# Aggregation of a graph network layer in two 64x128 array tiles, one per graph

### What does this kernel compute?

```python
hi_t = einsum('bid,de->bie', h, W1_w[:HID])[:, :, None, :] + einsum('bijd,de->bije', dep_emb, W1_w[HID:]) + W1_b
hj_t = einsum('bjd,de->bje', h, W2_w[:HID])[:, None, :, :] + einsum('bijd,de->bije', dep_emb, W2_w[HID:]) + W2_b
relevance = sum(hi_t * hj_t, axis=-1)
A = softmax(where(adj != 0, relevance, -1e9), axis=2)
h_syn = relu(einsum('bij,bjd->bid', A, h) @ gcn_w + gcn_b)
x = layernorm(x + h_syn @ Wo_w + Wo_b)
```

### What does the change do?

The probabilities are turned into a compact `probT` of 64 columns per tile, by one transpose of all 128 partitions for the blocks that stay in their quadrant and four that cross between quadrants, where there were eight. The aggregation makes one matmul per graph instead of one per tile: rows 0 to 63 of the array for the first graph, rows 64 to 127 for the second, each graph with a PSUM bank of its own (feature chunks 0 and 1 side by side in `wide[0]` or `wide[1]`, chunk 2 in a half of `wide[2]` or of `ps_score`). Relu and h_lo are taken per graph and bank, four operations a group instead of three. The last of the four out tiles is multiplied behind the aggregation instead of ahead of it, and h_hi and h_lo have two buffers for that. To make room, `onehot` of the other path lies over `y`. In the first group the aggregation waits for all three yT copies at once.

```diff
-        PB = Q * (S // B)
+        PB = 1 + Q
+        AGG = 2 * H
+        HALF = T * S
+        agg_pair = [wide[h] for h in range(H)]
+        agg_last = [wide[K - 1][:, 0:HALF], ps_score[:, HALF:2 * HALF]]
+        by_graph = lambda m: m.rearrange("p c (t h i) -> p h c t i", h=H, i=S)
...
             def h_high(i, o):
-                for c in range(K):
-                    act.wait_ge(agg_done, K * group(i, o) + c + 1)
-                    act.activation(h_hi[:, c, :], wide[c][:, :], ACT.Relu).then_inc(h_hi_ready, 1)
+                h_hi = h_hi2[:, o % 2]
+                g = group(i, o)
+                for h in range(H):
+                    act.wait_ge(agg_done, AGG * g + h + 1)
+                    act.activation(by_graph(h_hi[:, 0:2, :])[:, h],
+                                   agg_pair[h][:, :].rearrange("p (c t i) -> p c t i", c=2, t=T),
+                                   ACT.Relu).then_inc(h_hi_ready, 1)
+                for h in range(H):
+                    act.wait_ge(agg_done, AGG * g + H + h + 1)
+                    act.activation(by_graph(h_hi[:, 2:3, :])[:, h].squeeze(1),
+                                   agg_last[h].rearrange("p (t i) -> p t i", t=T),
+                                   ACT.Relu).then_inc(h_hi_ready, 1)
...
+                dve.transpose(probT[:, :, :].rearrange("p t i -> p (t i)"),
+                              prob[:, :, :].rearrange("p t j -> p (t j)")).then_inc(probT_ready, 1)
+                dve.wait_ge(probT_ready, PB * g + 1)
                 for q in range(Q):
-                    for n in range(S // B):
-                        first = q * B // S * S + n * B
-                        dve.transpose(probT[first:first + B, :, quadrant(q)],
-                                      prob[quadrant(q), :, n * B:(n + 1) * B]).then_inc(probT_ready, 1)
+                    other = q ^ 1
+                    dve.transpose(probT[quadrant(other), :, q % H * B:(q % H + 1) * B],
+                                  prob[quadrant(q), :, other % H * B:(other % H + 1) * B]
+                                  ).then_inc(probT_ready, 1)
...
                     if before:
-                        for t in range(T - 1):
+                        for t in range(T - 2):
                             add_residual(i, o - 1, t)
-                    h_low(i, o, 0)
+                    for h in range(H):
+                        h_low_pair(i, o, h)
+                    for h in range(H):
+                        h_low_last(i, o, h)
                     if before:
-                        add_residual(i, o - 1, T - 1)
-                    for c in range(1, K):
-                        h_low(i, o, c)
+                        for t in range(T - 2, T):
+                            add_residual(i, o - 1, t)
...
                 if o == 0:
-                    pe.wait_ge(zeroed, 4)
+                    pe.wait_ge(yT_ready, 2 * K)
                 for c in range(K):
-                    if o == 0:
-                        pe.wait_ge(yT_ready, K + c + 1)
                     for t in range(T):
-                        mm = pe.matmul(wide[c][:, t * P:(t + 1) * P], xw[:, t, c * P:(c + 1) * P],
-                                       probT[:, t, :], start=True, stop=True)
-                    mm.then_inc(agg_done, 1)
+                        for h in range(H):
+                            graph = slice(h * S, (h + 1) * S)
+                            into = (agg_pair[h][:, c * HALF:(c + 1) * HALF] if c < 2 else agg_last[h])
+                            mm = pe.matmul(into[:, t * S:(t + 1) * S], xw[graph, t, c * P:(c + 1) * P],
+                                           probT[graph, t, :], start=True, stop=True)
+                            if c >= 1 and t == T - 1:
+                                mm.then_inc(agg_done, 1)
...
                 scores(i, o)
                 if o >= 1:
-                    out_product(i, o - 1)
+                    out_product(i, o - 1, range(T - 1))
                 else:
                     y_product(i, 1)
                 aggregate(i, o)
+                if o >= 1:
+                    out_product(i, o - 1, (T - 1,))
```

More of the change, by code:

```diff
@@ L136, in build @@
         inv_sum = sb("inv_sum", [P, 2, T])
-        probT = sb("probT", [P, T, P])
-        h_hi = sb("h_hi", [P, K, GW], F32R)
-        h_lo = sb("h_lo", [P, K, GW], F32R)
+        probT = sb("probT", [P, T, S])
+        h_hi2 = sb("h_hi", [P, 2, K, GW], F32R)
+        h_lo2 = sb("h_lo", [P, 2, K, GW], F32R)
         y = sb("y", [P, 2, T, D])
@@ L159, in build @@
         q_all = sb("q_all", [P, S, NT])
-        onehot = sb("onehot", [P, S, NT])
+        onehot = y[:, :, :, :].rearrange("p s t d -> p (s t d)")[:, 0:S * NT].rearrange("p (s n) -> p s n", n=NT)
         type_iota = sb("type_iota", [P, NT])
@@ L519, in _ @@
             edge_test(1)
-            act.wait_ge(zeroed, 4)
+            act.wait_ge(zeroed, 3)
             act.wait_ge(uwc_ready, 2 * K)
@@ L543, in w_low @@
             def w_low():
-                dve.wait_ge(zeroed, 4)
+                dve.wait_ge(zeroed, 3)
                 dve.wait_ge(uwc_ready, 2 * K + 1)
@@ L650, in turn_probs @@
                 if o >= 1:
-                    dve.wait_ge(agg_done, K * g)
-                else:
-                    dve.wait_ge(zeroed, 4)
+                    dve.wait_ge(agg_done, AGG * g)
+                dve.transpose(probT[:, :, :].rearrange("p t i -> p (t i)"),
+                              prob[:, :, :].rearrange("p t j -> p (t j)")).then_inc(probT_ready, 1)
+                dve.wait_ge(probT_ready, PB * g + 1)
                 for q in range(Q):
-                    for n in range(S // B):
-                        first = q * B // S * S + n * B
-                        dve.transpose(probT[first:first + B, :, quadrant(q)],
-                                      prob[quadrant(q), :, n * B:(n + 1) * B]).then_inc(probT_ready, 1)
+                    other = q ^ 1
+                    dve.transpose(probT[quadrant(other), :, q % H * B:(q % H + 1) * B],
+                                  prob[quadrant(q), :, other % H * B:(other % H + 1) * B]
+                                  ).then_inc(probT_ready, 1)
             def score_offsets(i, o):
@@ L761, in last_group, with h_low_pair, h_low_last @@
                 normalise(T - 1)
[L763 to L767, removed]
-                                         op1=ALU.subtract).then_inc(h_lo_ready, 1)
+            def h_low_pair(i, o, h):
+                h_hi, h_lo = h_hi2[:, o % 2], h_lo2[:, o % 2]
+                dve.wait_ge(h_hi_ready, AGG * group(i, o) + h + 1)
+                dve.scalar_tensor_tensor(out=by_graph(h_lo[:, 0:2, :])[:, h],
+                                         in0=agg_pair[h][:, :].rearrange("p (c t i) -> p c t i", c=2, t=T),
+                                         scalar=0.0, in1=by_graph(h_hi[:, 0:2, :])[:, h], op0=ALU.max,
+                                         op1=ALU.subtract).then_inc(h_lo_ready, 1)
+            def h_low_last(i, o, h):
+                h_hi, h_lo = h_hi2[:, o % 2], h_lo2[:, o % 2]
+                dve.wait_ge(h_hi_ready, AGG * group(i, o) + H + h + 1)
+                dve.scalar_tensor_tensor(out=by_graph(h_lo[:, 2:3, :])[:, h].squeeze(1),
+                                         in0=agg_last[h].rearrange("p (t i) -> p t i", t=T),
+                                         scalar=0.0, in1=by_graph(h_hi[:, 2:3, :])[:, h].squeeze(1),
+                                         op0=ALU.max, op1=ALU.subtract).then_inc(h_lo_ready, 1)
             def step(i, o):
@@ L822, in step @@
                             tile_stats(i, o - 1, t)
[L823 to L826, removed]
+                    h_low_pair(i, o, 0)
+                    h_low_pair(i, o, 1)
+                    h_low_last(i, o, 0)
+                    h_low_last(i, o, 1)
                     add_residual(i, o - 1, T - 1)
-                    for t in range(2, T):
+                    for t in range(1, T):
                         tile_stats(i, o - 1, t)
@@ L833, in _ @@
             dve.memset(embT[DEP:DEP + 1, :], 1.0).then_inc(zeroed, 1)
-            dve.memset(probT[:, :, :], 0.0).then_inc(zeroed, 1)
             dve.memset(gw_hi[:, :, D:XC].bitcast(F32), 0.0).then_inc(zeroed, 1)
@@ L986, in y_product @@
                         else:
-                            pe.wait_ge(h_lo_ready, K * (g - 1) + c + 1)
+                            pe.wait_ge(h_lo_ready, AGG * (g - 1) + c + 1)
                     cols = slice(c * P, (c + 1) * P)
@@ L1019, in scores @@
                     pe.wait_ge(soft, SOFT * (g - 1) + 3)
+                    pe.wait_ge(h_lo_ready, AGG * g)
                 for t in range(T):
@@ L1027, in scores, with out_product @@
                 mm.then_inc(score_done, 1)
-            def out_product(i, o):
+            def out_product(i, o, tiles):
+                h_hi, h_lo = h_hi2[:, o % 2], h_lo2[:, o % 2]
                 g = group(i, o)
@@ L1033, in out_product @@
```

(6 more changed lines are left out.)

### Where does the old version spend its time?

One profiled execution on the slowest core, in us unless ns is written; L12 is line 12 of the kernel. 1 busy time (PEld: TensorE's weight loads), 2 busy tenths in 40 slices (PEclk: granted clock), 3 DMA queues, 4 the chain that ended last, 5 costly groups with the idle time before them and its releaser, 6 DMA issues.

```text
span 412.9 us, 7806 instructions
## 1 busy us (share of the span) xinstructions
PE 397.1 (96%) x2805; PEld 365.3 (88%) x2805; DVE 308.4 (75%) x710; ACT 144.5 (35%) x243; POOL 83.1 (20%) x83
## 2 busy tenths in 40 slices
PE   7997799999999999999999999999999999999992
PEld 6676599898989999898999999898999999898992
DVE  0668889678695959779595968779595968868495
ACT  2272142424334233424424242523424242523324
POOL 2004200403104040402204040401304040311304
PEclk9999699999999999999999999999999999999998
DMA  8994312532626061442626062362626063222204
GB/s 198 225 217 167 70 36 43 139 94 77 154 76 152 10 165 54 112 116 76 152 76 152 3 152 73 93 135 76 152 70 139 20 139 90 78 77 78 78 0 152
DMA packets 60526, 43.01 MB, mean 104 GB/s; under 512 B 42878, under 2 KB 60160, under 8 KB 60512
## 3 DMA queue, kind: packets, MB, share of 16 engines
q1 hardware_dynamic: 60384, 42.42, 42.0%
q0 software_dynamic: 128, 0.39, 0.4%
HBM read 30.23 MB, written 12.58 MB: 104 GB/s over the span
## 4 chain that ended last, share of the span: by engine, by line
PE 91%; DVE 4%; DMA 2%; issue 1%; POOL 1%; SPq 0%; DVEq 0%; ACT 0%; POOLq 0%
PE turn L963 48%; PE wide L963 25%; PE wide L1061 10%; PE ps_score L1024 6%; DMA w_d<-in_L_gnn_W_w 2%; PE wide L908 2%; DVE offset L666 1%; DVE y L709 1%; DVE stats L718 1%; DVE xT L637 1%; PE turn L888 1%; DVE xT_lo L643 0%; DVE h_lo L766 0%; SPq L261 0%; POOL rstd L383 0%
## 5 line engine op out<-in xcount | busy, mean ns | idle before, releaser
L777 DVE TENSOR_TENSOR xw<-turn,xw_bias 128x385 f32<-128x385 f32 x64 | 35.5, 557 | 61.1 <-PE turn L963 61.1
L366 POOL TENSOR_TENSOR rstd<-var_eps,minus_half 128x4 f32<-128x4 f32 x15 | 15.3, 1020 | 287.7 <-DVE var_eps L729 287.7
L963 PE MATMUL turn<-wo_hi,h_hi 128*128 128x384 f32 x192 | 65.9, 343 | 0.0
L963 PE MATMUL turn<-gw_lo,xT_hi 128*128 128x386 f32 x192 | 65.4, 341 | 0.0
L963 PE MATMUL turn<-gw_hi,xT_lo 128*128 128x386 f32 x192 | 65.4, 341 | 0.0
L963 PE MATMUL turn<-gw_hi,xT_hi 128*128 128x386 f32 x192 | 65.0, 338 | 0.0
L963 PE MATMUL wide<-xT_hi,g_hi 128*128 128x512 f32 x144 | 59.5, 413 | 5.4 <-DVE xT_lo L643 5.2
L963 PE MATMUL turn<-wo_hi,h_lo 128*128 128x384 f32 x192 | 64.2, 334 | 0.0
L963 PE MATMUL turn<-wo_lo,h_hi 128*128 128x384 f32 x192 | 64.2, 334 | 0.0
L356 POOL TENSOR_TENSOR x_res<-x_res,wo_bias 128x1536 f32<-128x1536 f32 x16 | 56.7, 3546 | 33.7 <-DMA x_res<-in_x 33.1
L483 ACT ACTIVATE h_hi<-wide 128x512 fp32r<-128x512 f32 x48 | 28.5, 597 | 83.6 <-PE wide L1061 83.6
(11 more groups left out here) (91 smaller groups left out, 562.9 us busy)
## 6 DMA issues: line engine op xcount, KB each, us to landing
x_in<-in_x SPq DMA_DIRECT2D x64, 192.0 KB, 4.2
x_res<-in_x SPq DMA_DIRECT2D x16, 768.0 KB, 4.6
out<-y SPq DMA_DIRECT2D x14, 768.0 KB, 5.5
adj_sb<-in_adj SPq DMA_DIRECT2D x4, 512.0 KB, 8.0
out<-y SPq DMA_DIRECT2D x8, 192.0 KB, 1.9
w_d<-in_L_gnn_W_w SPq DMA_DIRECT2D x3, 192.0 KB, 2.5
w_d<-in_L_gnn_W_w SPq DMA_DIRECT2D x1, 576.0 KB, 8.5
gcn_raw<-in_L_gnn_gcn_w SPq DMA_DIRECT2D x1, 576.0 KB, 9.2
```

The source lines that it names most:

```text
L366: pool.tensor_tensor(rstd[:, s, :], var_eps[:, :], minus_half[:, :], ALU.pow).then_inc(ln_step, 1)
L777: dve.tensor_tensor(xw[:, t, 0:D + 1], turn[t][:, 0:D + 1], xw_bias[:, :], ALU.add).then_inc(xw_ready, 1)
L963: mm = pe.matmul(dst, lhs, rhs, start=(k == 0 and n == 0), stop=(k == K - 1 and n == 2))
```

### How long did it take before?

| | before |
|---|---|
| median of three runs | 415.64 us |
| the profiled execution's own time | 414.71 us |
| its span in the profile | 412.9 us |
| PE busy | 397.1 us (96%) |
| VectorE (DVE) busy | 308.4 us (75%) |
| ScalarE (ACT) busy | 144.5 us (35%) |
| mean granted TensorE clock | 0.988 of full speed |

### What was expected?

The prediction took TensorE to bound the kernel, with 91% of the span. From 415.6 us it took 14.7 us (0.92 us a group, sixteen times) and added 0.8 us for the first wait: 401.7 us, forecast 402, range 399 to 417.

### Faster or slower?

The edit cost 1.4% of the run time.

The changed kernel takes 421.08 us (median of four runs, 419.06 to 422.17), the kernel before 415.51 us beside it. The ratio is 1.0139, 95% interval 1.0105 to 1.0172: slower by 1.4%, where 402 us was forecast.

The account below looks back on a forecast made before the run.

Parts of the forecast that it names:

- the nearest row: The scores, 48 instructions of 64 columns in column tiles, 1.55 us or 32 ns each, taken as the aggregation's new pace.
- The expected saving of 1.04 us a group: In the aggregation: 2.59 us a group falls to the scores' 1.55 us, before the price of re-tiling.
- The rival named for the slower side: In the aggregation: loads still 128 columns wide hold each pair of tiles at 108 ns, 419 us; slower had chance 0.22.
- Re-tiling the array: Around the aggregation: one more re-tiling in and out, about 0.1 us by the scores, leaving 0.92 us a group saved.
- The first group's wait: Once, before the first aggregation: it waits for all yT copies, one copy of 0.69 us, say 0.8 us.
- Turning the probabilities: On VectorE: about 1.6 us instead of 2.64 us, saving nothing on the path.
- The last out tile: Nine matmuls, 1.55 us, cover the first bank's Relu (0.6) and h_lo (0.7), so the next y product should not wait.

### Why was the prediction wrong?

The change came out 1.4% slower, 421.08 us against 415.51, where 402 us had been forecast. Point by point:

**The main cause.** The aggregation multiplies plain float32 tiles, and each of its instructions first loads 128 stationary columns. An instruction with such a load came every 110 ns in a full tile and a pair of them every 0.11 us in two tiles of 64 rows, with 128, 64 or 32 columns streamed behind it. Before, the load hid behind a stream of 128 columns of 107 ns: two things of about the same length, of which the aggregation's rows show only one pace, 108 ns. The change halved the stream and the rows and left the 128 columns. Two row tiles do run side by side, but a pair of them still takes 0.11 us, the time of one old instruction, so 24 pairs take what 24 instructions took and the change of tiles comes on top. The numbers: with 32 moving columns instead of 64 the stretch stayed at 2.80 us a group, with 128 in three quarters of its instructions at 2.83 us; with 96 stationary columns instead of 128 it fell to 2.18 us and the kernel to 410.9 us; and in the kernel before, with each stream cut in two halves that each load anew, an instruction still took 110 ns and the kernel went to 454.95 us. The section "LDWEIGHTS" of the Trainium skill's page "TensorE: Matmul & The Clock Gate" says that a load takes its columns divided by 1.2 in nanoseconds, whatever its rows; for 128 columns that makes 107 ns, for 96 it makes 80 ns, and the runs agree with a few ns on top (110 and about 85 ns). That the rows do not matter is shown less directly: the two 64-row tiles load at the same time, in records of 0.19 us like those of 128 rows.

**The step that failed** was the choice of the nearest row. The scores, 48 instructions of 64 moving columns in two array tiles, take 1.55 us, and the aggregation was expected to take the same. But the scores use column tiles: their stationary side is 64 columns wide, so load and stream are both half of those of a full tile with 128 moving columns. The row tiles kept the full load, and only their stream was halved. The expected saving of 1.04 us a group was a loss of 0.24 us (2.59 to 2.83 us).

**The rival named for the slower side was right in mechanism, and 2 us short in size.** It said that loads of 128 columns would hold a pair at 108 ns and gave 419 us against 421.08 measured; the slower side got a chance of 0.22. It deserved much more: the rows that the forecast rested on could not tell load from stream, since both explanations fit 108 ns for 128x128 and 32 ns for a 64-column column tile. The range ended at 417 us, below the price of that rival, and so it excluded a case that had been named with better than one chance in five.

**Re-tiling the array.** The forecast took 0.12 us a group for the passages into and out of the row tiles, the rival 0.15 us; it measured about 0.35 us. With the aggregation back in full tiles and all else of the change kept, a group took 23.39 us, with row tiles 23.73 us. Since a pair keeps the pace of a full instruction, the whole difference lies at the two ends. Going in, the distance from the last full matmul to the first of the aggregation is 0.27 us where 0.17 us was usual, and the first pair is followed after 0.16 us instead of 0.11. Coming out, 0.20 us pass between the last matmul of the aggregation and the next full one, against 0.03 us behind a full tile, and that next one holds its successor back by 0.28 us against 0.26 us. The longer first matmul behind the scores (0.44 us against 0.34), from which the forecast took its price, was no measure of this: behind full float32 tiles it lasts 0.42 us too.

**The first group's wait** for all three yT copies at once was expected at 0.8 us and measured 0.9 us, in all five kernels that had it.

**The rest of the change did what was expected.** Turning the probabilities takes 1.3 + 0.44 us instead of 2.64 us and is not on the path. The last out tile, put behind the aggregation, seems to cover Relu and h_lo: the groups of the kernel before varied between 23.37 and 23.78 us, those of the changed kernel lay at 23.73 or 23.74 us each. With the row tiles alone taken back the kernel took 414.24 us, 0.3% less than before (ratio 0.9972, 0.995 to 0.9995), in spite of the 0.9 us wait. Of the whole change, then, the row tiles cost 6.8 us (421.08 less 414.24): 16 groups of about 0.35 us are 5.5 us of that. The rest stays open; it is no more than single executions of the changed kernel differ by (419.06 to 422.17 us), and the granted clock of the first groups differs from trace to trace (0.72 to 0.91 of full speed between 36 and 54 us).

### What carries over to other kernels?

A plain float32 matmul instruction had two lengths in these runs, the stationary columns it loads and the moving columns it streams, and the longer one set the pace: 110 ns for 128 columns loaded and 64 streamed, 0.32 us for 128 loaded and 384 streamed. Before halving one of them, ask whether the other was hidden right behind it. Here array tiles of 64 rows by 128 columns saved nothing (a pair every 0.11 us), since they still loaded 128 columns, whereas tiles of 128 rows by 64 columns, with 64 columns streamed, ran at 32 ns an instruction. A row that is to lend its pace to a new operation must match it in both operands, and if a trace can't tell the two limits apart, the forecast has two cases of nearly equal weight and a range that holds both.

### What did the runs show of the hardware that was not expected?

Row tiles stream side by side: 128 moving columns in each of two tiles, 107 ns of stream each, fit in the same 0.11 us as 64 or 32. The section "Overview" of the Trainium skill's page "TensorEngine Tiling (Array Packing)" gives up to twice the speed for a contraction of 64; measured here, the same work took 2.83 us in row tiles and 2.59 us without.

A float32 load of 128 columns hides behind the stream of the instruction ahead in the same full tile: in the kernel before, a stream of 107 ns (from 0.32 us for 384 columns) and a load of about 110 ns (its pace with the stream halved) gave 108 ns together, not their sum.

In the run with 32 moving columns two steady groups lasted 25.1 us instead of 23.7 us. In both the granted clock fell from 2.4 to 1.2 GHz in the last 0.2 us of an aggregation (at 119.7 and 310.8 us) and rose again 3.4 us later, although TensorE never waited there: it had just run 2.8 us of row tiles that stream 32 columns each. None of the other kernels' steady groups showed that, and why it came in two groups out of thirteen is open.
